# A 2-D transform kept on chip: tile turned on TensorE, mirrored rows folded, columns in two 64-row halves

**Trace summary.** The page is one execution under the profiler, slowest core; times in us unless marked ns, Lnnn a source line. Parts: engine busy times, 40 slices in busy tenths (PEclk is TensorE's granted clock), DMA queues, the critical chain, the costliest instruction groups (busy, mean ns, idle before and its releaser), DMA issues.

```text
span 10140.6 us, 153877 instructions
## 1 busy us (share of the span) xinstructions
PE 8628.5 (85%) x49030; PEld 6554.3 (65%) x49030; DVE 6818.1 (67%) x10642; ACT 4898.7 (48%) x7143; POOL 1761.7 (17%) x1066
## 2 busy tenths in 40 slices
PE   5777677778999988899988888988888889889988
PEld 3555455346777766666777666776667666677766
DVE  6656665566666766666766666666666666666665
ACT  4333333025555555555555555555555555555555
POOL 0000000122222222222222222222222222222221
PEclk7666666789899999989999999999999999998999
DMA  6334342266666666666666666666666666666665
GB/s 242 148 132 155 147 158 103 62 157 149 148 150 150 154 150 155 153 152 151 152 150 149 149 149 148 149 154 152 150 149 155 148 157 150 149 151 151 150 149 121
DMA packets 1761675, 1507.62 MB, mean 149 GB/s; under 512 B 1611264, under 2 KB 1645152, under 8 KB 1712480
## 3 DMA queue, kind: packets, MB, share of 16 engines
q1 hardware_dynamic: 1761520, 1507.03, 58.8%
q0 software_dynamic: 112, 0.05, 0.0%
HBM read 916.60 MB, written 590.35 MB: 149 GB/s over the span
## 4 chain that ended last, share of the span: by engine, by line
PE 48%; POOL 16%; DMA 13%; issue 11%; DVE 10%; SPq 1%; ACT 1%; DVEq 0%; POOLq 0%; ACTq 0%
PE bank L1454 12%; POOL arena L526 9%; DMA arena<-map_turn 6%; POOL arena L517 6%; DMA map_turn<-arena 6%; PE bank L1477 5%; PE bank L1478 5%; PE bank L1504 4%; PE bank L1533 4%; DVE arena L801 3%; PE bank L1274 3%; PE bank L1487 2%; PE bank L1316 2%; PE bank L1320 2%; PE bank L1306 1%
## 5 line engine op out<-in xcount | busy, mean ns | idle before, releaser
L1454 PE MATMUL bank<-dft_h,arena 128*128 128x128 f32 x8192 | 1339.1, 319 | 8.0 <-ACT arena L655 4.6
L670 ACT ACTIVATE arena<-bank 128x512 f32<-128x512 f32 x1024 | 595.1, 595 | 1553.4 <-PE bank L1478 1386.1
L1454 PEld LDWEIGHTS bank<-dft_h,arena 128*128 128x128 f32 x8192 | 1204.4, 228 | 63.3 <-ACT arena L707 32.6
L1477 PE MATMUL bank<-arena,dft_w 128*128 128x512 f32 x2048 | 1176.6, 658 | 0.0
L517 POOL TENSOR_TENSOR arena<-arena 128x2048 f32<-128x2048 f32 x128 | 585.3, 4573 | 3147.1 <-DVE arena L1004 3147.1
L1004 DVE TENSOR_TENSOR arena<-arena,bank 128x512 f32<-128x512 f32 x1024 | 691.3, 686 | 578.4 <-PE bank L1406 565.9
L1478 PE MATMUL bank<-arena,dft_w 128*128 128x496 f32 x2048 | 1080.1, 610 | 0.0
L1498 PEld LDWEIGHTS bank<-arena 128*128 128x128 f32 x8192 | 945.1, 192 | 57.8 <-issue 57.8
L526 POOL TENSOR_TENSOR arena<-arena 128x1024 f32<-128x1024 f32 (+4 forms) x640 | 972.1, 1519 | 40.1
L1498 PE MATMUL bank<-arena 128*128 128x128 f32 x8192 | 963.7, 276 | 0.0
L1429 PE MATMUL bank<-taps,arena 128*128 128x128 f32 x8192 | 959.0, 278 | 0.9 <-ACT arena L638 0.9
(11 more groups left out here) (237 smaller groups left out, 13470.8 us busy)
## 6 DMA issues: line engine op xcount, KB each, us to landing
arena<-in_x SPq DMA_DIRECT2D x256, 2048.0 KB, 7.7
turn<-arena SPq DMA_DIRECT2D x128, 2048.0 KB, 6.3
arena<-turn SPq DMA_DIRECT2D x256, 1024.0 KB, 12.4
out<-arena SPq DMA_DIRECT2D x512, 512.0 KB, 2.7
arena<-low SPq DMA_DIRECT2D x768, 68.0 KB, 3.1
arena<-map_turn SPq DMA_DIRECT2D x512, 96.0 KB
low<-arena SPq DMA_DIRECT2D x96, 256.0 KB, 2.7
map_turn<-arena SPq DMA_DIRECT2D x256, 96.0 KB, 2.9
```

What stands on the lines that cost most here:

```text
L1454: ins = mm(bank[2 + k % 2][:, c * P:(c + 1) * P], G2[:, (4 * k + c) * P:(4 * k + c + 1) * P], dft_h[:, :], start=True, stop=True)
L1477: mm(dst, dft_w[:, 0:P], ah[:, c0:c0 + 16, sign:sign + 32], start=True, stop=False)
```

**Timings so far.**

- time, median of 3 runs: 10124.39 us (10115.46 to 10125.81)
- span of the profiled execution (no time of its own is recorded beside it): 10140.6 us
- TensorE busy, whole span: 8628.5 us (85%)
- VectorE busy: 6818.1 us (67%)
- ScalarE busy: 4898.7 us (48%)
- GpSimd busy: 1761.7 us (17%)
- TensorE busy, 5000 to 6000 us: 892.27 of 1000 us, granted clock 0.92
- moved by DMA: 1507.62 MB in 1,761,675 packets, 1,611,264 of them under 512 B
- `arena<-turn` (tile read back as rows): 256 issues, 1024 KB each, 12.4 us to landing

**Reference program.**

```python
gx = x.reshape(bg, cg, h, w)                       # normalised per group
gated = gx * sigmoid(xh_g) * sigmoid(transpose(xw_g))
x1 = (gated - mu) / sqrt(var + EPS) * gn_gamma + gn_beta
dw = lax.conv_general_dilated(gx, w_dw, ...)       # 3x3, one filter a channel
x2 = einsum('oc,bchw->bohw', w_pw, dw) + b_pw
freq_mag = abs(fft.rfft2(gx, norm='ortho'))
fm = freq_mag.mean(axis=-1)
fmap = bilinear_resize(fm, h, w)
freq_feat = fmap[:, None] * w_fp.sum(axis=1) + b_fp
s1 = softmax(x1.mean(axis=(-2, -1))); s2 = softmax(x2.mean(axis=(-2, -1)))
wts = einsum('bc,bchw->bhw', s1, x2) + einsum('bc,bchw->bhw', s2, x1)
out = gx * sigmoid(wts[:, None] + freq_feat)
```

**Change tried.** The tile no longer goes through DRAM. One product per two image rows now has an identity and the taps side by side as its moving operand (164 columns), so it gives the turned pixels and the filter's sums together; ScalarE copies both to SBUF. Row h and row 63-h lie next to each other and are folded by the row transform's matrix; the column transform runs as products of 64 contraction rows, partitions 0 to 63 and 64 to 127, each into its own bank. VectorE sums frequencies, and one product turns the sums. Tiles of 512 columns become pairs of banks with 1024. The gate's statistics, softmax and weights move from the end of a period into the next one.

```diff
+TURN = P + 9 * NG
+TURN_FILLS = [(0, 6), (6, 6), (12, 6), (18, 6), (24, 6), (30, 2)]
...
 # SyncE
-            def turn_out(i, u):
...
-                sp.dma_start(turn[u], X[u]).then_inc(turned, 16)
-
-            def turn_in(i, u):
...
 # GpSimd, front
-                pool.tensor_tensor(TR[:, 0:2048], X[u][:, 0:2048], X[u][:, 2048:4096],
-                                   op=ALU.add).then_inc(pool_front.done("col0"), 1)
+                for s in range(2):
+                    pool.wait_ge(vector_front.sem, vector_front.at(i, f"add{2 * s + 1}"))
+                    pool.tensor_tensor(TR[:, 1024 * s:1024 * s + 1024].rearrange("p (h w) -> p h w", w=64), rows[:, 0, :, s],
+                                       rows[:, 1, :, s], op=ALU.add).then_inc(pool_front.done(f"half{s}"), 1)
...
+                pool.wait_ge(vector_front.sem, vector_front.at(i, "var"))
+                pool.tensor_tensor(PAR[u][:, 6:7], PAR[u][:, 4:5], POWER, op=ALU.pow).then_inc(pool_front.done("rstd"), 1)
...
 # ScalarE
+            def turned(i):
+                for k, (c0, n) in enumerate(TURN_FILLS):
...
+                    act.activation(TP[:, 1 + c0:1 + c0 + n, :].rearrange("p (a h) m -> p a h m", h=m),
+                                   src[:, :, :, P:TURN], ACT.Copy).then_inc(scalar_turn.done(f"t{k}"), 1)
+                    act.activation(XT[:, :, c0:c0 + n, :].rearrange("p j (a h) m -> p a h j m", h=m),
+                                   src[:, :, :, 0:P].rearrange("p a h (j m) -> p a h j m", j=2),
+                                   ACT.Copy).then_inc(scalar_turn.done(f"a{k}"), 1)
...
             def period(i, u, new=True):
-                nyquist_turned(i)
-                for k in range(8):
-                    rows_done(i, k)
-                    if k % 2 and begun(i - 1):
-                        add_mean(i - 1, 1 - u, k // 2)
-                if new:
-                    front(i + 1, 1 - u)
+                rows_done(i, 0)
+                rows_done(i, 1)
+                gate_stats(i)
+                rows_done(i, 2)
+                gate_softmax(i)
+                rows_done(i, 3)
                 spectrum(i, u, new)
+                if begun(i - 1):
+                    for q in range(1, 4):
+                        add_mean(i - 1, 1 - u, q)
                 frequencies(i)
                 if new:
-                    gate_stats(i + 1)
-                    taps2(i + 1)
+                    gate(i + 1, 1 - u)
+                    turned(i + 1)
                 back(i)
...
 # VectorE
+            def frequency_sum(i, s):
...
             def period(i, u, new=True):
-                constant(i)
                 if new:
                     add_low(i + 1, 1 - u)
+                weights(i)
+                if new:
                     sums(i + 1, 1 - u)
                 nyquist(i)
...
 # TensorE
+            def turn_fill(i, u, k):
...
+                    ins = mm(at_, X[u][:, (c0 + c) * P:(c0 + c + 1) * P], turn[:, :], start=True, stop=True)
...
             def row_transform(i, k):
...
-                for c in range(4):
-                    ins = mm(bank[2 + k % 2][:, c * P:(c + 1) * P], G2[:, (4 * k + c) * P:(4 * k + c + 1) * P],
-                             dft_h[:, :], start=True, stop=True)
+                for c in range(8):
+                    n = 8 * k + c
+                    data = XT[:, :, :, n::GC].rearrange("p j h e -> p (j h e)")
+                    ins = mm(bank[2 + 2 * (k % 2) + c // 4][:, (c % 4) * P:(c % 4 + 1) * P], data,
+                             dft_row[:, :], start=True, stop=True)
...
             def column_transform(i, k, new):
...
-                mm(dst, dft_w[:, 0:P], ah[:, c0:c0 + 16, sign:sign + 32], start=True, stop=False)
-                mm(dst[:, :, 1 - sign:32 - sign], dft_w[:, (1 + sign) * P:(2 + sign) * P], ah[:, c0:c0 + 16, 33:64],
...
+                for part, w, t, low_ in ((0, COS, E_COS, 0), (0, NSIN, O_SIN, 1), (1, SIN, O_COS, 0), (1, COS, E_SIN, 1)):
+                    for j in range(2):
+                        s = slice(64 * j, 64 * j + 64)
+                        dst = bank[2 * (k % 2) + j][:, 256 * part:256 * part + 256].rearrange("p (n k) -> p n k", k=32)
+                        ins = mm(dst[:, :, low_:32], dft_col[s, w], AH[s, 8 * k:8 * k + 8, t, 0:32 - low_],
+                                 start=(low_ == 0), stop=(low_ == 1))
...
+            def frequency_turn(i):
...
+                mm(bank[4][:, 0:128], FMS, natural[:, :], start=True, stop=True).then_inc(tensor_spectrum.done("t"), 1)
```

More of the change, by code:

```diff
@@ L45, in constants @@
     c = {}
[L46 to L61, removed]
+    pix = np.arange(64) + 0.5
+    kw = np.arange(32)
+    cosw = np.cos(2 * math.pi * np.outer(pix, kw) / 64) / 8
+    sinw = np.sin(2 * math.pi * np.outer(pix, kw + 1) / 64) / 8
+    row = np.stack([np.concatenate([cosw, s * cosw, s * sinw, sinw], axis=1) for s in (1, -1)])
+    c["dft_row"] = row.reshape(P, 4 * 32)
+    kh = np.concatenate([np.arange(32), [32], -np.arange(1, 32)])
+    ang = 2 * math.pi * np.outer(pix[:32], kh) / 64
+    col = []
+    for m in (np.cos(ang), -np.sin(ang), np.sin(ang)):
+        one = np.einsum("ab,hk->habk", np.eye(2), m / 8).reshape(64, P)
+        col.append(np.concatenate([one, one], axis=0))
+    c["dft_col"] = np.concatenate(col, axis=1)
+    natural = np.zeros((64, 64))
+    natural[np.arange(64), kh % 64] = 1
+    c["natural"] = np.kron(np.eye(2), natural)
+    ures = np.zeros((2, HH, GC))
     for i in range(64):
@@ L65, in constants @@
         i1 = min(i0 + 1, 31)
[L66 to L69, removed]
-    shifts = []
[L71 to L82, removed]
+        p, hf = (0, i) if i < HH else (1, 63 - i)
+        ures[p, hf, i0] += 1 - (x - i0)
+        ures[p, hf, i1] += x - i0
+    resize = np.zeros((P, 2, 2, HH, 2, 2))
+    for p in range(2):
+        for c2 in range(2):
+            for pg in range(2):
+                resize[pg * GC:(pg + 1) * GC, p, c2, :, pg, c2] = ures[p].T / KW
+    c["resize"] = resize.reshape(P, 4 * P)
+    shifts = []
+    for _, _, kw_, sides in SHIFT_PLAN:
+        m = np.zeros((2, 64, 2, 64))
+        for p in sides:
+            for w in range(64):
+                if 0 <= w + kw_ - 1 < 64:
+                    m[p, w + kw_ - 1, p, w] = 1
+        shifts.append(m.reshape(P, P))
     c["shifts"] = np.concatenate(shifts, axis=1)
@@ L101, in constants @@
     return {"c_" + n: np.ascontiguousarray(a, dtype=np.float32) for n, a in c.items()}
-ARG_BANKS = [0, 1, 2, 3, 5, 4, 0, 1]
+ARG_PAIRS = [2, 0, 1, 2]
 SCORE_BANKS = [6, 3]
 EARLY = 4
-TAP_FILLS = [(0, 11), (11, 11), (22, 10)]
-SHIFT_PLAN = [(kh * 3 + kw, d) for kh in range(3) for kw in range(3) for d in (-1, 0, 1)
-              if any(0 <= ho + (kh - 1) - 2 * d < 2 for ho in range(2))]
+TURN = P + 9 * NG
+TURN_FILLS = [(0, 6), (6, 6), (12, 6), (18, 6), (24, 6), (30, 2)]
+SHIFT_PLAN = [(kh * 3 + kw, d, kw, sides) for kh in range(3) for kw in range(3)
+              for d, sides in ([(0, (0, 1))] if kh == 1 else [(kh - 1, (0,)), (1 - kh, (1,))])]
 class Steps:
@@ L151, in steps @@
             return Steps(sem(name), names)
-        bank = [ctx.enter_context(nc.psum_tensor(f"bank{k}", [P, 512], F32)) for k in range(8)]
+        pair = [ctx.enter_context(nc.psum_tensor(f"pair{k}", [P, 1024], F32)) for k in range(4)]
+        bank = [pair[k // 2][:, (k % 2) * 512:(k % 2 + 1) * 512] for k in range(8)]
         ident = sb("ident", P)
@@ L241, in build @@
         GT = carve(PIX)
[L242 to L245, removed]
+        XT = carve(PIX).rearrange("p (j h m) -> p j h m", j=2, h=HH)
+        TP = carve(34 * 9 * NG).rearrange("p (h m) -> p h m", h=34)
+        AH = carve(PIX).rearrange("p (n t k) -> p n t k", t=4, k=32)
+        MAG = carve(P * KW // 2).rearrange("p (j n k) -> p j n k", j=2, k=KW)
+        SQ = [carve(1024).rearrange("p (j r n k) -> p j r n k", j=2, r=2, k=32) for _ in range(2)]
+        SQN = carve(P).rearrange("p (j r n) -> p j r n", j=2, r=2)
+        FMS = carve(P)
+        TS = carve(P)
         SIG = [carve(1024) for _ in range(4)]
@@ L258, in build @@
         PAR = [carve(32) for _ in range(2)]
+        MEAN = [carve(1) for _ in range(2)]
         SM = carve(64)
@@ L310, in build @@
         YL = [sem(f"low_slot{k}_landed") for k in range(2)]
-        tensor_front = steps("tensor_front", [f"up{q}" for q in range(8)] + ["stats"])
-        vector_front = steps("vector_front", [f"add{q}" for q in range(8)]
-                   + ["pairs", "rows", "alt", "total", "mean", "msq", "var", "shift", "std", "offset", "r64", "altn", "gx", "cat"])
+        tensor_front = steps("tensor_front", [f"up{q}" for q in range(4)] + ["stats"])
+        vector_front = steps("vector_front", [f"add{q}" for q in range(4)]
+                   + ["rows", "total", "mean", "msq", "var", "shift", "std", "offset", "r64", "gx", "cat"])
         scalar_front = steps("scalar_front", ["sq"])
-        pool_front = steps("pool_front", ["col0", "rstd"] + [f"col{k}" for k in range(1, 6)])
```

(178 more changed lines are left out.)

293 lines of the change are left out of this document (110 added, 183 removed).

**Effect.** The kernel now needs 3.4% more time.

The changed kernel takes 10,459.85 us (10,458.49 to 10,481.0, 4 runs) against 10,123.7 us: 1.0338 times the time before (a ratio of means), 95% interval 1.032 to 1.0356. It is slower, by 336 us or about 2.6 us a period.

A forecast was written before the change was run, and what follows sets the result against it. It took the second stage to bound the kernel, 128 periods of about 63.4 us, TensorE busiest. Of about 10 us less TensorE work, about 3.3 us a period would be saved, 420 us in all: 9,700 us, range 9,330 to 10,180.

The forecast's parts named there:

- balance of TensorE's work: Second stage, each period: TensorE's added and removed products together, about 10 us less work with overlapping halves, 3 us without.
- the slower side: Whole kernel: the case of ending slower than before, at about 10,350 us, chance of slower 0.17.
- another 2 us a period: Second stage: what strided weight reads or the longer chain might cost, making the kernel slower if the halves take turns.
- the longer chain: Second stage: reciprocal root after all GpSimd's sums, then normalising, gating, maps and arguments in one chain; might cost 2 us a period.
- the halves took turns: Column transform: without overlap its 14.1 us stays, about 63 us a period; overlap was given 0.65.
- The halves overlap: Column transform: both 64-row halves run at once, from 14.1 to about 7 us a period; chance 0.65.
- The channel sum: TensorE, each period: its 16 products of 3.65 us become one, -3.4 us.
- The turning products: TensorE, each period: 36 more columns in each of 32 products, +2.0 us.
- ScalarE's new copies: ScalarE, each period: some 5,200 elements to copy out of PSUM, about 6 us.
- The wait for the maps: TensorE, each period: stands still about 3.1 us until map rows land; the maps' trip may shorten, no size given.
- the lighter queues: DMA queues: the transposing traffic leaves them, which may shorten the maps' trip; no size given.
- The rival: Second stage: the longer chain and late gate's tail set the time; without gaps, within 100 us of 10,460; no chance given.

**Why the prediction was wrong.**

The prediction was 9,700 us, from a balance of TensorE's work a period that came to about 10 us less, of which 3.3 us were to reach the end. Measured were 10,460 us.

**The main cause.** The change reads the stationary operand of two groups of products with gaps, the row transform as every 32nd and the weight map as every 9th float32 word, and that about doubles the time from one pass to the next at the full clock, from 0.11 to 0.12 us to 0.22 and 0.24. With both read as neighbouring words and nothing else changed the kernel took 9,618 us, 5.2% less than the kernel before; with the gap of 32 words put into the row transform of the kernel before, that one took 10,806 us, 6.4% more.

**The step that failed.** The balance of TensorE's work had no term for reading the stationary operand with gaps. Strided weight reads stood only in the sentence on the slower side, as "another 2 us a period" together with the longer chain, and only if the halves took turns as well; they overlapped, and it was slower all the same. With the gaps gone TensorE's busy time fell from 8,690 to 7,469 us, 9.5 us in each of 128 periods: 5.3 us in the row transform, 3.2 in the weight map, and most of the rest in the group sum, whose second half then ran at the full clock (3.82 us instead of 5.44). That is as much as the balance took away; beside the kernel before (8,629 us) the changed one has 0.5 us a period more work for TensorE, not 10 less. The row transform's share is 5.3 us and not four times 3.73 less 2.00, because the first quarter of its passes ran at a granted clock of 0.50 (1.2 of 2.4 GHz), where the gap costs little: 3.88 us with it, 3.78 without. Of the 9.5 us, 6.6 reached the end (842 us in 128 periods); TensorE's waits took up the rest, for over the whole second stage they grew from 8.6 to 11.4 us a period when the gaps were gone (6.6 in the kernel before). The hint stood in the new kernel: `n::GC` and `tap::9` in operands that TensorE loads anew for every product.

**What held.** The halves overlap: 64 passes of the column transform take 7.05 us where the granted clock is 1.00, as forecast, and 8.69 us in the measured kernel, where it was 0.80 in this stretch. The channel sum fell from 3.65 us to one product of 0.49. The turning products went from 7.4 to 9.6 us, +2.2 instead of +2.0. TensorE never stood still in front of them, so ScalarE's new copies cost it nothing there. The wait for the maps fell from 3.1 to 1.8 us, but that the lighter queues did this is not shown: with the gaps gone and the same traffic it is 3.4 us, so a TensorE that came later explains the shorter wait as well. Without the gaps the forecast is 0.9% above the measured time (9,700 against 9,618). That is not luck alone: TensorE's busy time is then 9.1 us a period below that of the kernel before, where about 10 were forecast, and 4.2 us of it reached the end (9,618 against 10,150 us, the kernel before in the same session), where 3.3 were. So the term that failed is this one.

**What was too small on the other side.** If the halves took turns, the prediction expected about 63 us a period, 3 more than with overlap. With both halves on the same 64 rows the kernel took 12,628 us, 17 us a period more than the changed one: 64 passes took 26.4 us instead of 8.7, because each ran alone and the granted clock fell to 0.51 while they did. TensorE had been busy with products of half the array's rows, one at a time, without a pause; why the clock fell stays open.

**The rival.** That the longer chain through ScalarE, VectorE and GpSimd sets the time is out as the main cause: with the gaps gone and that chain as it was, the time fell by 842 us. It is not free: 11 us a period of waits are left then, which no run took apart.

**What to carry to other kernels.**

Count the stationary operand's access pattern as a cost of its own. In products of 128 columns at the full clock, a step of four or more float32 words about doubled the time of a pass here, while every 2nd word was nearly free (9,656 against 9,618 us). The first thing to try would be to put the gap where the operand is written, or on the moving operand; neither was tried here, so what the gap would cost there is not known. And when 64-row products replace 128-row ones, see to it that neighbours use different halves of the array; in the one run that took turns both the overlap and the clock were lost.

**What the runs showed of the hardware.**

The size of the price of a gap was not expected: loads of 128 float32 columns took a median of 192 ns as neighbouring words, 197 as every 2nd, 330 as every 4th, 336 as every 9th and 313 as every 32nd. The gap counted at the full clock: 16 passes took 3.73 us with every 32nd word and 2.00 with neighbouring ones at a granted clock of 1.00, but 3.88 and 3.78 at 0.50. At that clock passes without a gap already take as long as passes with it at the full clock. The Trainium skill, "SBUF — State Buffer", section "Door 1: The DMA port swizzle", says that SBUF is read in lines of 16 bytes and that two hits on a line are needed for full speed. The runs agree: every 2nd word leaves two to a line, every 4th one. The same section names a step of 4 float32 words as free; here it was not (330 ns against 192), and the measurement decides.

The second was the clock. The column transform with overlapping halves ran at 0.80 in the changed kernel and at 1.00 in a period of the run with the row transform's gap gone; the same number of passes on one half of the rows ran at 0.51 for 25.7 us without an idle moment. The Trainium skill, "TensorE: Matmul & The Clock Gate", Part 3, says that products in distinct row groups run concurrently; 7.05 us with them against 26.4 us without agrees as to the direction. Of that factor of 3.7 the clock makes about 2 (1.00 against 0.51), and about 1.9 is left for the lost overlap.
